# A recurrent graph network on one core: another order of the products in each step, preparation and results spread over more steps

## The chip, the cores and the metric

The kernel runs on one core of a Trainium2 chip. The core has a matrix engine (TensorE, PE in the rows), a vector engine (VectorE, DVE), an engine for activation functions (ScalarE, ACT), a general engine (GpSimd, POOL) and a queue engine that issues most transfers (SyncE, SP). Each of them works through its own list of instructions in order and waits on semaphores for the others. The metric is the device time of one execution in microseconds (us). Before the change it is 417.29 us, the median of 3 runs (417.1 to 417.9).

## The reference

`x` holds 32 graphs of 256 nodes with 128 features, `adj` a 256x256 adjacency matrix of zeros and ones for each, `nodemask` a mask of nodes. The input is normalised over the features and clipped at zero, goes through five layers that share one GRU cell, is masked and added to `x`:

```python
h = jnp.maximum(_layernorm(x, axis=-1), 0.0)
A = (adj != 0).astype(x.dtype)
for l in range(5):
    m = jnp.einsum('bnd,de->bne', h, weight[l])
    agg = jnp.einsum('bij,bid->bjd', A, m)
    gi = agg @ w_ih.T + b_ih;  gh = h @ w_hh.T + b_hh     # three gates of 128 each: r, z, n
    r = sigmoid(i_r + h_r);  z = sigmoid(i_z + h_z)
    n = tanh(i_n + r * h_n)
    h = (1.0 - z) * n + z * h
return x + h * mask[..., None]
```

## The kernel before

Two graphs are one pair, so that a tile has 128 features as partitions and 512 nodes as columns. There are 16 pairs in 4 groups of 4, and 5 layers: 80 steps, numbered k = 0 to 79. A group goes through all its layers before the next group starts: steps 0 to 19 are group 0, 20 to 39 group 1, and so on. Four pairs take turns, so a pair's new state is needed again only four steps later.

Numbers are split into two fp16 parts, a high part and the rest (`hi`, `lo`), and each product of two split tiles is three matmuls. `VT` holds the product of a layer's weight with `w_ih`, so the aggregate is formed from the state directly. A step of a pair is this:

- PE: `aggregate(k)` forms the aggregate of the next step (k+1) from `hN`, the state with nodes as partitions, and `A`, in eight matmuls of 256 columns into `p_agg`. The gates take eighteen matmuls of 512 columns. Nine multiply the pair's own state `hT` by `WT` (into `p_r`, `p_hn`, `p_z`), nine the aggregate `agg` by `VT` (into `p_r`, `p_z`, `p_in`). `p_r` and `p_z` add up both kinds.
- ACT, in this order in step k: the tanh of step k-1 (L484), the sigmoid of r (L527), the high part of the next aggregate (L533), the high part of the new state of step k-1 (L540), the sigmoid of z (L546).
- DVE: `sums(k-1)` adds `p_in` to r*h_n (L715), `minus_n` (L698) and `new_state` (L706) form the new state of step k-1, then r*h_n of step k (L781, "t" below) and the low part of the next aggregate (L674).
- POOL: the low part of the new state (L845) and z*h (L853, "zh").
- SP: the transposing transfer that makes `hN` of the new `hT`.

There is one bank each for `p_r`, `p_z`, `p_hn` and `p_in`. So the first matmul into `p_r` waits until the sigmoid of the step before has read it (`s_r`), the first into `p_z` for the sigmoid of z (`s_z`), that into `p_hn` for t (`s_t`), that into `p_in` for the sums (`s_u`). The products of the aggregate wait for its low part (`s_agglo`).

Beside these steps stand two kinds of other work. Preparation turns the input of a later pair into its first state, in stages that `prepared(k, stage)` places: statistics of `x` (L746), moments (L660 to L666), rstd and shift on POOL (L819, L822), the normalised state on ACT (L503), its parts (L519, L813), a transfer that makes `hT`, the adjacency tile (L682) and the fp32 state `h` (`first_sum`, L690). One pair is prepared at a time, every four steps, stage 0 in steps 4, 8, 12 and 16 of a group; the first four pairs are prepared in steps -4 to 0. Results are written for each pair after its last layer: DVE adds the two parts (L625) and masks them (L633), POOL adds `x` (L806), SP writes; before the change all in step k+3 for a pair whose last step is k. The last four pairs end in another way: step 76 goes through POOL (L831, L836, L806), steps 77 to 79 are transposed back by PE and finished by DVE (L649).

Weights and biases are set up before step 0 and in the first steps. `mask_t` and the biases come from a transposed tile of PE (L601 to L605). `prepared` before the change gives a step and a buffer for a stage, and for later groups an optional second stage number is used instead (`later`). The order of the work of each engine is written out by hand in its `step(k)`.

Of the kernel before, what the change touches and what calls it, by code (L numbers as in the profile page):

```python
# [26 lines left out]
EARLY = 1  # L27
LAST_SPLIT = STEPS - DIRECT - 1
EPS = 1e-5

# [6 lines left out]
def gnn_program(nc, x, adj, nodemask, weight, w_ih, w_hh, b_ih, b_hh, out):  # L37
# [6 lines left out]
    with ctx:  # L44
# [168 lines left out]
        def end_count(k):  # L213

            return k - GLAST * (group(k) + 1)

        def first(k):

            return real(k) and k % GSTEPS < GP
# [26 lines left out]
        def _(sp):  # L246
# [19 lines left out]
            def first_parts(k):  # L266

                if p := prepared(k, 2):
                    q, _ = p
                    wait(sp, s_h0lo, q + 1)  # L270
                    wait(sp, s_ht0, 16 * q)
                    to_features(q).then_inc(s_ht0, 16)

            def step(k):
                if k >= -1 and (p := prepared(k, 0)):
                    load_adj(*p)
                    if GP <= k < STEPS - GSTEPS - GP:
                        load_x(p[0] + 1)
                first_parts(k)
                if split(k - 1):  # L280
                    o, w = k - 1, (k - 1) % 2
                    wait(sp, s_lo, o + 1)
                    wait(sp, s_hn[w], 16 * half(o))
                    to_nodes(slot(o)).then_inc(s_hn[w], 16)
                if -PREP + 1 < k < -1 and (p := prepared(k, 0)):
                    load_adj(*p)
                if k == 0:
                    load_x(GP)
                if end(k - 3) and split(k - 3) and k - 3 != LAST_SPLIT:
                    o, w = k - 3, (k - 3) % 2  # L290
                    e = end_count(o)
                    wait(sp, s_y, e + 1)
                    sp.dma_start(out_v[slot(o)], y[w].rearrange("p (c d) -> p c d", c=CH)
                                 ).then_inc(s_out[w], 16)
                for i, (o, c0, c1) in enumerate(LAST):
                    if o == k - 2:
                        wait(sp, s_yd, i + 1)
                        sp.dma_start(out_v[slot(o), :, c0:c1, :], y_last[o - (STEPS - DIRECT)][:, c0:c1, :]
                                     ).then_inc(s_out_last[i], 16)
# [17 lines left out]
        def _(pe):  # L317
# [71 lines left out]
            def step(k):  # L389
# [11 lines left out]
                if real(k):  # L401
# [19 lines left out]
                    wait(pe, s_r, k)  # L421
                    products(p_r, 0, WT, (hi, lo), True, False)
                    wait(pe, s_agglo, k + 1)
                    products(p_r, 0, V, (ahi, alo), False, True).then_inc(s_pr, 1)
                    wait(pe, s_t, k)
                    products(p_hn, 2, WT, (hi, lo), True, True).then_inc(s_phn, 1)
                    aggregate(k)
                    if k == 0:
                        pe.wait_ge(s_bias, 1)
                    if k == STEPS - 1:  # L430
# [8 lines left out]
                        return  # L439
                    wait(pe, s_z, k)  # L440
                    products(p_z, 1, WT, (hi, lo), True, False)
                    products(p_z, 1, V, (ahi, alo), False, True).then_inc(s_pz, 1)
# [10 lines left out]
        def _(act):  # L453
# [41 lines left out]
            def first_state(k, part):  # L495

                if p := prepared(k, 0 if part == 0 and k >= GP else 1):
                    q, w = p
                    if part == 0:
                        wait(act, s_shift, q + 1)  # L500
                        wait(act, s_h0lo, before(q))
                    for c in range(2 * part, 2 * part + 2):
                        t = nc.scalar.activation(h0[w][:, c, :], xs[:, q, c, :], ACT.Relu,  # L503
                                                 bias=shift[w][:, c:c + 1], scale=rstd[w][:, c:c + 1])
                    if part == 1:
                        t.then_inc(s_x0, 1)

            def step(k):
                if k < 0:
                    setup(k)  # L510
                if real(k - 1):
                    for i, cols in cuts(k - 1):
                        candidate(k - 1, i, cols)
                    if k == STEPS:
                        last_gate(1)
                if p := prepared(k, 2):
                    q, w = p
                    wait(act, s_x0, q + 1)
                    nc.scalar.activation(hN[:, q, 0, :, :], h0[w][:, :, :], ACT.Copy).then_inc(s_h0hi, 1)  # L519
# [42 lines left out]
        def _(dve):  # L562
# [8 lines left out]
            def setup(k):  # L571
# [9 lines left out]
                if k == -PREP + 1:  # L581
# [16 lines left out]
                    assert own[0] == OWN_TOP  # L598
                if k == -1:
                    dve.wait_ge(s_pe_setup, 8)  # L600
# [16 lines left out]
            def result_parts(k):  # L617

                if end(k - 3) and k - 3 < LAST_SPLIT:
                    o, w = k - 3, (k - 3) % 2  # L620
                    e = end_count(o)
                    wait(dve, s_hn[w], 16 * (half(o) + 1))
                    wait(dve, s_out[w], 16 * half(e))
                    parts = hN[:, slot(o), :, :, :].rearrange("p t c d -> p t (c d)")
                    nc.vector.tensor_tensor(y[w], parts[:, 0, :], parts[:, 1, :], ALU.add).then_inc(s_ysum, 1)  # L625

            def masked(k):

                if end(k - 3) and k - 3 < LAST_SPLIT:
                    o, w = k - 3, (k - 3) % 2  # L630
                    wait(dve, s_ysum, end_count(o) + 1)
# [23 lines left out]
            def moments_of(k):  # L655

                if p := prepared(k, 0):
                    q, w = p
# [18 lines left out]
            def adjacency_tile(k):  # L677

                if p := prepared(k, 1 if k < GP else 2):
                    q, w = p  # L680
# [48 lines left out]
            def step(k):  # L729
# [19 lines left out]
                if k == -PREP + 2:  # L749
# [3 lines left out]
                    nc.vector.scalar_tensor_tensor(VT[:, 0, 1, :], p_v[0], scales[:, 0:1], VT[:, 0, 0, :],  # L753
                                                   ALU.mult, ALU.subtract).then_inc(s_weights, 1)
                if k < 0:
                    moments_of(k)
                if k > 0:
                    setup(k)
                result_parts(k)
                direct_result(k)  # L760
                if k >= GP:
                    adjacency_tile(k)
                    first_sum(k)
                if real(k - 1):
                    minus_n(k, *cuts(k - 1)[0])
                if k >= 0:
                    moments_of(k)
                masked(k)
                if k <= 0:
                    setup(k)  # L770
# [24 lines left out]
        def _(pool):  # L795
# [13 lines left out]
            def step(k):  # L809
                if p := prepared(k, 2):  # L810
                    q, w = p
                    wait(pool, s_h0hi, q + 1)
                    nc.gpsimd.tensor_tensor(hN[:, q, 1, :, :], h0[w][:, :, :], hN[:, q, 0, :, :], ALU.subtract  # L813
                                            ).then_inc(s_h0lo, 1)
                if p := prepared(k, 0):
                    q, w = p
# [6 lines left out]
                                            ).then_inc(s_shift, 1)  # L823
                if end(k - 3) and split(k - 3) and k - 3 != LAST_SPLIT:
                    residual(k - 3)
                if k == LAST_SPLIT + 2:
# [50 lines left out]
```

## Time and profile before

| what | value |
|---|---|
| runs, median (lowest to highest) | 417.29 us (417.1 to 417.9) |
| the profiled execution | 415.39 us |
| its span, first to last instruction | 413.6 us |
| PE matmuls busy | 392.9 us, 95% of the span |
| DVE busy | 344.2 us, 83% |
| ACT busy | 305.3 us, 74% |
| POOL busy | 251.7 us, 61% |

The span leaves out some 1.8 us of the execution's time that lie outside the first and the last instruction. Matmuls are pipelined: a record of 0.38 us overlaps the next one, which starts 0.21 to 0.22 us later, so the time that a run of matmuls costs is read from start to start. "Idle before, releaser" in square brackets is how long an engine had stood still ahead of an instruction and what let it go on.

### The profile page before, as it was taken

Reading aid. Unit: us, or ns where it says so; the run is one execution under the profiler, and the core shown is the slowest. Engines: PE = TensorE matmul, PEld = TensorE weight load, DVE = VectorE, ACT = ScalarE, POOL = GpSimd, SP = SyncE. Lnnn points to the kernel's source line nnn. Section 1 sums busy time; section 2 is a strip of 40 time slices with the busy share of each in tenths; the row PEclk is TensorE's granted clock in tenths of the full one; section 3 lists DMA queues with packets and bytes.
Section 4 is the critical chain, followed back from the end, with each engine's and each line's share of the span. In section 5 each row is a group of like instructions: output and inputs, shape, how many; then the busy total and the mean of one; then the engine's idle time right before and its main releaser. Section 6 shows DMA issues by size and latency. Waiting matters only on the chain.

```text
span 413.6 us, 6634 instructions
## 1 busy us (share of the span) xinstructions
PE 392.9 (95%) x2125; PEld 209.2 (51%) x2125; DVE 344.2 (83%) x656; ACT 305.3 (74%) x490; POOL 251.7 (61%) x228
## 2 busy tenths in 40 slices
PE   4779999899999999999999999999999999999993
PEld 3335555455545555555545555555554555555552
DVE  5999888788899888888899888788899867776677
ACT  4766878587866877887867797878777777677662
POOL 2645656465678655575678666665568754445544
PEclk9999999999999999999999999999999999999998
DMA  7743555464644665554535555456435433322243
GB/s 217 196 92 53 135 83 138 65 141 80 140 88 105 157 94 131 78 128 78 140 63 120 122 120 123 105 134 95 102 77 104 101 53 68 61 51 53 51 53 101
DMA packets 125135, 42.35 MB, mean 102 GB/s; under 512 B 99046, under 2 KB 125100, under 8 KB 125100
## 3 DMA queue, kind: packets, MB, share of 16 engines
q1 hardware_dynamic: 123680, 41.24, 48.1%
q10 hardware_dynamic: 1420, 0.69, 0.6%
q8 instruction: 17, 0.28, 0.3%
q14 instruction: 18, 0.15, 0.1%
HBM read 13.34 MB, written 4.19 MB: 42 GB/s over the span
## 4 chain that ended last, share of the span: by engine, by line
PE 59%; issue 12%; POOL 10%; DVE 10%; DMA 4%; ACT 4%; DVEq 0%; POOLq 0%; ACTq 0%
PE p_agg L385 11%; PE p_z L412 5%; PE p_z L411 5%; PE p_z L410 5%; PE p_r L410 5%; PE p_r L412 5%; PE p_r L411 5%; POOL zh L853 5%; POOL hT L845 4%; DMA hT<-hN 3%; PE p_hn L412 3%; PE p_hn L410 3%; PE p_hn L411 3%; PE p_in L412 2%; PE p_in L411 2%
## 5 line engine op out<-in xcount | busy, mean ns | idle before, releaser
L845 POOL TENSOR_TENSOR hT<-h,hT 128x512 f16<-128x512 f32 x77 | 89.1, 1157 | 105.7 <-ACT hT L540 105.7
L853 POOL TENSOR_TENSOR zh<-z,h 128x512 f32<-128x512 f32 (+1 forms) x81 | 108.3, 1336 | 3.0 <-ACT z L492 1.9
L385 PE MATMUL p_agg<-A,hN 128*128 128x256 f16 x640 | 82.9, 273 | 0.2 <-POOL hN L813 0.2
L385 PEld LDWEIGHTS p_agg<-A,hN 128*128 128x128 f16 x640 | 62.5, 98 | 24.9 <-POOL hN L813 0.7
L533 ACT ACTIVATE agg<-p_agg 128x512 f16<-128x512 f32 x80 | 47.7, 596 | 32.3 <-PE p_agg L385 31.9
L715 DVE TENSOR_TENSOR ru<-ru,p_in 128x512 f32<-128x512 f32 (+1 forms) x81 | 54.6, 675 | 14.2 <-PE p_in L412 14.0
L546 ACT ACTIVATE z<-p_z,bias_z,scales 128x512 f32<-128x512 f32 x79 | 60.9, 770 | 6.0 <-PE p_z L412 6.0
L540 ACT ACTIVATE hT<-h 128x512 f16<-128x512 f32 x77 | 48.3, 627 | 19.4 <-DVE h L706 17.6
L527 ACT ACTIVATE ru<-p_r,bias_r,scales 128x512 f32<-128x512 f32 x80 | 60.8, 760 | 0.2 <-PE p_r L412 0.2
L781 DVE SCALAR_TENSOR_TENSOR ru<-p_hn,bias_hn,ru 128x512 f32<-128x512 f32 x80 | 59.2, 740 | 0.5 <-ACT ru L527 0.5
L674 DVE TENSOR_TENSOR agg<-p_agg,agg 128x512 f16<-128x512 f32 x80 | 54.3, 678 | 0.0
L698 DVE SCALAR_TENSOR_TENSOR p_y<-z,p_y 128x512 f32<-128x512 f32 x38 | 26.3, 692 | 20.6 <-ACT p_y L484 20.6
L484 ACT ACTIVATE p_y<-ru,bias,scales 128x512 f32<-128x512 f32 x38 | 29.5, 777 | 15.2 <-DVE ru L715 15.2
L484 ACT ACTIVATE p_s<-ru,bias,scales 128x512 f32<-128x512 f32 x38 | 29.5, 777 | 14.8 <-DVE ru L715 14.8
L410 PE MATMUL p_r<-agg,VT 128*128 128x512 f16 x80 | 30.4, 380 | 6.0 <-DVE agg L674 6.0
L698 DVE SCALAR_TENSOR_TENSOR p_s<-z,p_s 128x512 f32<-128x512 f32 x38 | 26.3, 692 | 9.9 <-ACT p_s L484 8.3
L410 PE MATMUL p_r<-hT,WT 128*128 128x512 f16 x80 | 30.3, 379 | 2.1 <-DMA hT<-hN 1.5
L819 POOL TENSOR_TENSOR rstd<-var_s,minus_half 128x4 f32<-128x4 f32 x16 | 16.7, 1041 | 22.9 <-DVE minus_mean L666 22.9
L410 PE MATMUL p_in<-agg,VT 128*128 128x512 f16 x80 | 30.3, 379 | 0.1
L412 PE MATMUL p_hn<-hT,WT 128*128 128x512 f16 x80 | 30.3, 379 | 0.0
L410 PE MATMUL p_hn<-hT,WT 128*128 128x512 f16 x80 | 30.3, 379 | 0.0
L411 PE MATMUL p_r<-agg,VT 128*128 128x512 f16 x80 | 30.3, 379 | 0.0
(136 smaller groups left out, 767.5 us busy)
## 6 DMA issues: line engine op xcount, KB each, us to landing
adj_in<-in_adj SPq DMA_DIRECT2D x16, 512.0 KB, 4.1
xs<-in_x SPq DMA_DIRECT2D x14, 256.0 KB, 4.3
out<-adj_in SPq DMA_DIRECT2D x14, 256.0 KB, 2.5
hN<-hT SPq DMA_TRANSPOSE x77, 3.1
xs<-in_x SPq DMA_DIRECT2D x1, 512.0 KB, 3.8
h<-in_L_gnn_weight SPq DMA_DIRECT2D x1, 320.0 KB, 5.1
hT<-hN SPq DMA_TRANSPOSE x16, 3.1
out<-adj_in ACTq DMA_DIRECT2D x1, 256.0 KB, 2.4
```

The lines of the kernel that those rows point to most:

```text
L385: t = nc.tensor.matmul(p_agg[w][:, b * N:(b + 1) * N], hN[:, pair, part, 2 * b + hf, :], A[:, pair, 2 * b + hf, :], start=(m == 0), stop=( ...
L410: nc.tensor.matmul(out, table[:, 0, c:c + D], m[0], start=start, stop=False)
L411: nc.tensor.matmul(out, table[:, 0, c:c + D], m[1], start=False, stop=False)
L412: return nc.tensor.matmul(out, table[:, 1, c:c + D], m[0], start=False, stop=stop)
L484: nc.scalar.activation(n_home(o)[:, cols], ru[o % 2][:, cols], ACT.Tanh, bias=bias[:, 2:3], scale=scales[:, 2:3]).then_inc(s_n, 1)
L527: nc.scalar.activation(ru[k % 2][:, :], p_r[:, :], ACT.Sigmoid, bias=bias_r[:, :], scale=scales[:, 2:3]).then_inc(s_r, 1)
L546: nc.scalar.activation(z[k % 2][:, :], p_z[:, :], ACT.Sigmoid, bias=bias_z[:, :], scale=scales[:, 2:3]).then_inc(s_z, 1)
L674: nc.vector.tensor_tensor(agg[w][:, 1, :], p_agg[w][:, :], agg[w][:, 0, :], ALU.subtract).then_inc(s_agglo, 1)
L715: nc.vector.tensor_tensor(ru[w][:, cols], ru[w][:, cols], p_in[:, cols], ALU.add).then_inc(s_u, 1)
L781: nc.vector.scalar_tensor_tensor(ru[k % 2][:, :], p_hn[:, :], bias_hn[:, :], ru[k % 2][:, :], ALU.add, ALU.mult).then_inc(s_t, 1)
L845: nc.gpsimd.tensor_tensor(hT[:, pair, 1, :], h[:, pair, :], hT[:, pair, 0, :], ALU.subtract).then_inc(s_lo, 1)
L853: nc.gpsimd.tensor_tensor(zh[k % 2][:, cols], z[k % 2][:, cols], h[:, slot(k), cols], ALU.mult).then_inc(s_zh, 1)
```

## The change

Five things change.

1. PE: in each step the nine products of the own state come first (`p_r`, `p_hn`, `p_z`), then the aggregate's for `p_r`, the next aggregate, the aggregate's for `p_z` and for `p_in`. The last step (79) keeps its own tail.
2. Preparation of the later pairs is spread: moments, rstd, shift and the first half of the normalised state one step later than the statistics, its second half another step later, the parts and the transfer of `hT` at stage 3.
3. `first_sum` of these pairs goes from DVE to POOL, two steps after the transfer was issued.
4. Results of a pair: the sum and the mask are put into steps of their own (`SUM_AT`, `MASK_AT`), the addition of `x` and the transfer one step after the mask.
5. The masks and biases (L601 to L605) are computed in step -2, ahead of the moments of that step, where they stood in step -1.

```diff
+SUM_AT = (19, 21, 23, 31)
+MASK_AT = (20, 22, 27, 35)
...
+        def ending(k, at):
+
+            return next((o for o in range(LAST_SPLIT) if end(o) and k == GSTEPS * group(o) + at[o % GP]), None)
...
             def first_parts(k):
 
-                if p := prepared(k, 2):
+                if p := prepared(k, 2, 3):
...
-                if end(k - 3) and split(k - 3) and k - 3 != LAST_SPLIT:
-                    o, w = k - 3, (k - 3) % 2
-                    e = end_count(o)
-                    wait(sp, s_y, e + 1)
+                if (o := ending(k - 1, MASK_AT)) is not None:
+                    w = o % 2
+                    wait(sp, s_y, end_count(o) + 1)
...
                     wait(pe, s_r, k)
                     products(p_r, 0, WT, (hi, lo), True, False)
+                    wait(pe, s_t, k)
+                    products(p_hn, 2, WT, (hi, lo), True, True).then_inc(s_phn, 1)
+                    if k == 0:
+                        pe.wait_ge(s_bias, 1)
+                    if k < STEPS - 1:
+                        wait(pe, s_z, k)
+                        products(p_z, 1, WT, (hi, lo), True, False)
                     wait(pe, s_agglo, k + 1)
                     products(p_r, 0, V, (ahi, alo), False, True).then_inc(s_pr, 1)
-                    wait(pe, s_t, k)
-                    products(p_hn, 2, WT, (hi, lo), True, True).then_inc(s_phn, 1)
                     aggregate(k)
-                    if k == 0:
-                        pe.wait_ge(s_bias, 1)
...
-                    wait(pe, s_z, k)
-                    products(p_z, 1, WT, (hi, lo), True, False)
                     products(p_z, 1, V, (ahi, alo), False, True).then_inc(s_pz, 1)
...
             def first_state(k, part):
 
-                if p := prepared(k, 0 if part == 0 and k >= GP else 1):
+                if p := prepared(k, 1, 1 + part):
...
-                if k == -1:
+                if k == -PREP + 2:
                     dve.wait_ge(s_pe_setup, 8)
                     nc.vector.tensor_scalar(mask_t[:, :], p_z[:, 0:64], 1.0 / S_H, None, ALU.mult)
...
             def result_parts(k):
 
-                if end(k - 3) and k - 3 < LAST_SPLIT:
-                    o, w = k - 3, (k - 3) % 2
+                if (o := ending(k, SUM_AT)) is not None:
+                    w = o % 2
...
             def masked(k):
 
-                if end(k - 3) and k - 3 < LAST_SPLIT:
-                    o, w = k - 3, (k - 3) % 2
+                if (o := ending(k, MASK_AT)) is not None:
+                    w = o % 2
...
             def moments_of(k):
 
-                if p := prepared(k, 0):
+                if p := prepared(k, 0, 1):
...
+                    setup(k)
                 if k < 0:
                     moments_of(k)
                 if k > 0:
                     setup(k)
                 result_parts(k)
+                masked(k)
                 direct_result(k)
                 if k >= GP:
+                    moments_of(k)
                     adjacency_tile(k)
-                    first_sum(k)
                 if real(k - 1):
                     minus_n(k, *cuts(k - 1)[0])
-                if k >= 0:
-                    moments_of(k)
-                masked(k)
-                if k <= 0:
+                if k <= 0 and k != -PREP + 2:
                     setup(k)
...
             def step(k):
-                if p := prepared(k, 2):
+                if k >= GP and (p := prepared(k, 3, 5)):
+                    q, _ = p
+                    wait(pool, s_ht0, 16 * (q + 1))
+                    nc.gpsimd.tensor_tensor(h[:, q, :], hT[:, q, 0, :], hT[:, q, 1, :], ALU.add).then_inc(s_h0, 1)
+                if p := prepared(k, 2, 3):
...
-                if end(k - 3) and split(k - 3) and k - 3 != LAST_SPLIT:
-                    residual(k - 3)
+                if (o := ending(k - 1, MASK_AT)) is not None:
+                    residual(o)
```

PE's list in a step of the first group. `hT,WT` are products of the own state, `agg,VT` those of the aggregate, `A,hN` is the next step's aggregate. Before:

```order
L412 MATMUL p_r<-hT,WT 128x512
L410 MATMUL p_r<-agg,VT 128x512
L411 MATMUL p_r<-agg,VT 128x512
L412 MATMUL p_r<-agg,VT 128x512
L410 MATMUL p_hn<-hT,WT 128x512
L411 MATMUL p_hn<-hT,WT 128x512
L412 MATMUL p_hn<-hT,WT 128x512
L385 MATMUL p_agg<-A,hN 128x256 x8
L410 MATMUL p_z<-hT,WT 128x512
L411 MATMUL p_z<-hT,WT 128x512
L412 MATMUL p_z<-hT,WT 128x512
L410 MATMUL p_z<-agg,VT 128x512
```

And now:

```order
L417 MATMUL p_r<-hT,WT 128x512
L415 MATMUL p_hn<-hT,WT 128x512
L416 MATMUL p_hn<-hT,WT 128x512
L417 MATMUL p_hn<-hT,WT 128x512
L415 MATMUL p_z<-hT,WT 128x512
L416 MATMUL p_z<-hT,WT 128x512
L417 MATMUL p_z<-hT,WT 128x512
L415 MATMUL p_r<-agg,VT 128x512
L416 MATMUL p_r<-agg,VT 128x512
L417 MATMUL p_r<-agg,VT 128x512
L390 MATMUL p_agg<-A,hN 128x256 x8
L415 MATMUL p_z<-agg,VT 128x512
```

The aggregate's products for `p_r` and the next aggregate went behind three (the next aggregate) or six (`p_r`) more products of the own state; `p_hn` and `p_z` begin earlier.

DVE's list at the end of a group, steps 19 and 20 (the numbers are buffers). `adj_in1` is where a result is put together. Before:

```order
L715 TENSOR_TENSOR ru0<-ru0,p_in 128x512
L625 TENSOR_TENSOR adj_in1<-hN 128x512
L690 TENSOR_TENSOR h<-hT 128x512
L698 SCALAR_TENSOR_TENSOR p_y<-z0,p_y 128x512
L633 TENSOR_TENSOR adj_in1<-adj_in1,mask_t 128x512
L706 SCALAR_TENSOR_TENSOR h<-p_y,zh0 128x512
L781 SCALAR_TENSOR_TENSOR ru1<-p_hn,bias_hn,ru1 128x512
L674 TENSOR_TENSOR agg0<-p_agg0,agg0 128x512
```

And now:

```order
L721 TENSOR_TENSOR ru0<-ru0,p_in 128x512
L631 TENSOR_TENSOR adj_in1<-hN 128x512
L704 SCALAR_TENSOR_TENSOR p_y<-z0,p_y 128x512
L712 SCALAR_TENSOR_TENSOR h<-p_y,zh0 128x512
L786 SCALAR_TENSOR_TENSOR ru1<-p_hn,bias_hn,ru1 128x512
L680 TENSOR_TENSOR agg0<-p_agg0,agg0 128x512
L721 TENSOR_TENSOR ru1<-ru1,p_in 128x512
L639 TENSOR_TENSOR adj_in1<-adj_in1,mask_t 128x512
```

`h<-hT` has left DVE and the mask has gone from step 19 to step 20, behind the sums of its step.

DVE's list ahead of step 0, from the low part of the first product table `VT` on. Before:

```order
L753 SCALAR_TENSOR_TENSOR VT<-p_agg1,scales,VT 128x384
L660 BN_AGGR moments0<-stats0 128x2 x4
L664 TENSOR_SCALAR var_s0<-moments0 128x4
L666 TENSOR_SCALAR minus_mean0<-moments0 128x4
L682 TENSOR_SCALAR A<-adj_in1 128x1024
L674 TENSOR_TENSOR agg0<-p_agg0,agg0 128x512
```

And now:

```order
L759 SCALAR_TENSOR_TENSOR VT<-p_agg1,scales,VT 128x384
L607 TENSOR_SCALAR mask_t<-p_z 128x64
L608 COPY bias<-p_z 128x6
L609 TENSOR_TENSOR bias_r<-bias 128x1
L610 TENSOR_TENSOR bias_z<-bias 128x1
L611 TENSOR_SCALAR bias_hn<-bias,scales 128x1
L666 BN_AGGR moments0<-stats0 128x2 x4
L670 TENSOR_SCALAR var_s0<-moments0 128x4
L672 TENSOR_SCALAR minus_mean0<-moments0 128x4
L688 TENSOR_SCALAR A<-adj_in1 128x1024
L680 TENSOR_TENSOR agg0<-p_agg0,agg0 128x512
```

Five short instructions now stand ahead of the moments of the third pair; before, they stood behind the moments of the fourth.

## Rows read from the trace of the kernel before

**Rows 1.** The view of cores: span and granted clock.
```profile
core 0: 413.6 us, clock 0.995
```
**Rows 2.** The waits: who waited for whom, us in total, times, longest.
```profile
PE p_r L410 <- DVE agg L674: 6.0, 7, 1.5
```
**Rows 3.** Windows cut at first products: length, busy (x) of PE, PEld, DVE, ACT, POOL.
```profile
78.05:84.47 6.42, 4.93 (x27) 2.46 (x26) 6.21 (x19) 4.16 (x7) 3.64 (x5) 1.00 0.32 56
...
117.78:123.42 5.64, 4.93 (x27) 2.45 (x26) 5.40 (x10) 4.04 (x7) 5.01 (x4) 1.00 0.41 93
```
**Rows 4.** Timeline of an undisturbed step: start, length, engine, [idle before, releaser].
```profile
386.90 0.38 PE L410 MATMUL p_r<-hT,WT 128*128 128x512 f16 x1
...
388.55 0.76 ACT L527 ACTIVATE ru<-p_r,bias_r,scales 128x512 f32<-128x512 f32 x1
...
389.92 0.60 ACT L533 ACTIVATE agg<-p_agg 128x512 f16<-128x512 f32 x1 [0.61 <-PE p_agg L385]
...
390.41 0.62 ACT L540 ACTIVATE hT<-h 128x512 f16<-128x512 f32 x1
...
391.01 0.38 PE L410 MATMUL p_in<-agg,VT 128*128 128x512 f16 x1
391.11 1.15 POOL L845 TENSOR_TENSOR hT<-h,hT 128x512 f16<-128x512 f32 x1 [2.38 <-ACT hT L540]
391.21 0.78 ACT L546 ACTIVATE z<-p_z,bias_z,scales 128x512 f32<-128x512 f32 x1 [0.18 <-PE p_z L412]
...
391.66 0.38 PE L410 MATMUL p_r<-hT,WT 128*128 128x512 f16 x1
391.86 0.69 DVE L715 TENSOR_TENSOR ru<-ru,p_in 128x512 f32<-128x512 f32 x1 [0.54 <-PE p_in L412]
...
392.58 0.78 ACT L484 ACTIVATE p_y<-ru,bias,scales 128x512 f32<-128x512 f32 x1 [0.59 <-DVE ru L715]
...
393.40 0.70 DVE L698 SCALAR_TENSOR_TENSOR p_y<-z,p_y 128x512 f32<-128x512 f32 x1 [0.85 <-ACT p_y L484]
...
394.13 0.69 DVE L706 SCALAR_TENSOR_TENSOR h<-p_y,zh 128x512 f32<-128x512 f32 x1
...
394.74 0.74 DVE L781 SCALAR_TENSOR_TENSOR ru<-p_hn,bias_hn,ru 128x512 f32<-128x512 f32 x1
...
395.40 0.68 DVE L674 TENSOR_TENSOR agg<-p_agg,agg 128x512 f16<-128x512 f32 x1
```
**Rows 5.** Timeline of DVE in step 19.
```profile
113.83 0.68 DVE L625 TENSOR_TENSOR adj_in<-hN 128x512 f32<-128x512 f16 x1
114.92 1.26 DVE L690 TENSOR_TENSOR h<-hT 128x512 f32<-128x512 f16 x1 [0.41 <-DMA hT<-hN]
...
116.71 0.68 DVE L633 TENSOR_TENSOR adj_in<-adj_in,mask_t 128x512 f32<-128x512 f32 x1
```
**Rows 6.** Timeline of the start, steps -1 to 4.
```profile
18.33 0.21 DVE L601 TENSOR_SCALAR mask_t<-p_z 128x64 f32<-128x64 f32 x1
...
18.92 0.69 DVE L682 TENSOR_SCALAR A<-adj_in 128x1024 f16<-128x1024 f32 x1
...
28.55 0.74 DVE L781 SCALAR_TENSOR_TENSOR ru<-p_hn,bias_hn,ru 128x512 f32<-128x512 f32 x1
...
29.95 0.39 PE L410 MATMUL p_r<-agg,VT 128*128 128x512 f16 x1 [1.48 <-DVE agg L674]
...
40.62 0.39 PE L410 MATMUL p_r<-agg,VT 128*128 128x512 f16 x1 [0.34 <-DVE agg L674]
```
**Rows 7.** Timeline of the last steps, 78 and 79.
```profile
401.40 1.16 POOL L831 TENSOR_TENSOR adj_in<-hN 128x512 f32<-128x512 f16 x1 [3.15 <-DMA hN<-hT]
...
403.89 0.69 DVE L706 SCALAR_TENSOR_TENSOR h<-p_y,zh 128x512 f32<-128x512 f32 x1 [0.19 <-POOL zh L853]
```
**Rows 8.** Timeline: an adjacency tile on DVE beside zh on POOL, step 10.
```profile
69.10 1.27 POOL L853 TENSOR_TENSOR zh<-z,h 128x512 f32<-128x512 f32 x1
...
69.34 1.58 DVE L682 TENSOR_SCALAR A<-adj_in 128x1024 f16<-128x1024 f32 x1
```

More of the change, by code:

```diff
@@ L677, in adjacency_tile @@
             def adjacency_tile(k):
-                if p := prepared(k, 1 if k < GP else 2):
+                if p := prepared(k, 1, 2):
                     q, w = p
@@ L809, in step @@
             def step(k):
-                if p := prepared(k, 2):
+                if k >= GP and (p := prepared(k, 3, 5)):
+                    q, _ = p
+                    wait(pool, s_ht0, 16 * (q + 1))
+                    nc.gpsimd.tensor_tensor(h[:, q, :], hT[:, q, 0, :], hT[:, q, 1, :], ALU.add).then_inc(s_h0, 1)
+                if p := prepared(k, 2, 3):
                     q, w = p
@@ L814, in step @@
                                             ).then_inc(s_h0lo, 1)
-                if p := prepared(k, 0):
+                if p := prepared(k, 0, 1):
                     q, w = p
```

## The prediction

> **What bounds the kernel now.** First the view of cores: the clock stays at 0.995 of full, so no time goes to a slower TensorE [rows 1]. Then the timeline of one undisturbed step, 76, cut at its first product. The next step's first product stands 4.76 us later (391.66 less 386.90) and PE has no idle note in between [rows 4]. So an undisturbed step is as long as its matmuls, and no order of them makes it shorter: 80 x 4.76 = 381 of the 413.6 us. Three products of 512 columns, a triple, cost 0.65 us (391.66 less 391.01); a step has six triples, so the aggregate's eight matmuls cost 4.76 - 6 x 0.65 = 0.86. What can be won is PE's idle time. The waits say that the first product of the aggregate for `p_r` stood idle for DVE's low part seven times [rows 2], and the windows show two of the steps where that happened away from the start: 6.42 us for step 12 and 5.64 us for step 20, with the usual 27 or 28 matmul records in each [rows 3]. Steps 40 and 60 look like step 20 (5.64 and 5.65); all other steps from 5 to 77 take 4.76. Last the start and the end, where chains through several engines set the time [rows 6, 7].
>
> **The margins in a step, before and after.** Times are from the step's first product. Before, DVE's t starts at 394.74 - 386.90 = 7.84, its low part follows 0.66 later (395.40) and ends at some 9.2. The aggregate's first product for `p_r` needs it at 4.76 + 4.76 + 0.65 = 10.17. So DVE may be 1.0 us late, no more.
>
> After, the first nine products take 1.94, `p_r` is complete at 2.58, the aggregate at 3.45, `p_z` at 4.10 as now. An ACT instruction starts 0.20 after the last product (391.01 to 391.21), so:
> - r runs from 2.8 to 3.5 (it ran from 1.65, rows 4), the high part of the aggregate from 3.65, that of the state 0.49 later (390.41 less 389.92), at 4.14 to 4.76, and z at some 4.7 to 5.5. PE wants `p_z` free at 4.76 + 1.29 = 6.05: margin 0.5, where it was above 1.5. This is the tightest new one.
> - DVE: the sums at 4.96, tanh at 5.68, `minus_n` at 6.50 as now. POOL's low part goes from 4.21 to 4.85 (0.08 behind ACT), ends at 6.0, zh at 7.27, so `new_state` starts at 7.35 instead of 7.23 and ends at 8.05. t waits for r of the next step, 4.76 + 3.55 = 8.3, and ends at 9.05. `p_hn` wants that at 9.52 + 0.65 = 10.17: margin 1.1 behind t itself, and 0.25 more before t is touched.
> - The low part ends at 9.7 and is wanted at 9.52 + 1.94 = 11.46: margin 1.75 instead of 1.0.
> So an undisturbed step stays at 4.76, and the wait that showed in rows 2 gets the most room [rows 4].
>
> **The four long steps.** In step 19 DVE does, between its sums and `new_state`, the sum of a result (0.60 start to start), waits 0.41 for the transfer of `hT`, runs `first_sum` (1.26, 1.19 start to start) and the mask (0.60): 2.8 us, of which 0.85 lie in the idle time before `minus_n`. That is 1.95 late against 1.0 allowed, and step 20 is 0.88 long [rows 3 to 5]. Now `first_sum` is on POOL two steps after the transfer's issue, the mask one step later: one instruction of 0.68 per step is left, inside the 0.85. In step 12 the wait was for a late transfer of `hT`; DVE no longer waits for it. I cost these waits at nothing: gain 1.66 + 0.88 + 0.88 + 0.89 = 4.31 us. Next late are the new margins, at least 1.1 on DVE. Bounds: all of it, or 2.0 less if the preparation meets a new margin.
>
> POOL takes over twelve sums of some 1.16 (its low part of the same size, rows 4). It works 1.15 + 1.27 of each 4.76 and so has 2.3 idle. At most two extra pieces meet (this sum and rstd with shift, or the addition of `x`), 2.4 us, which makes the low part late by 0.1. SP issues the same transfers, the low part's 0.64 later; the next aggregate of that pair stands 0.65 later too, so its slack is the same.
>
> **DVE and POOL on one port.** The adjacency tile beside zh took 1.58 and ended 0.55 after zh did (70.92 against 70.37) [rows 8]; POOL's pair of instructions now fills 0.1 to 2.5 of a step, all of DVE's idle time. Waiting for both ends, a tile would end at 7.27 + 0.55 = 7.8, `new_state` at 9.2 instead of 8.05. t then ends 0.25 before it is wanted, and z, behind a late high part of the state, ends 0.2 before. So still no wait, but nearly. The Trainium skill (SBUF — State Buffer, Who interferes with whom) states an exclusive lock: a VectorE instruction with two SBUF inputs or in a two-port mode and a GpSimd one block each other for a whole instruction. The trace agrees, with the 1.58 us just shown. By that rule sums and masks of results are held up as well, and the second rival has what that would cost.
>
> **The start.** The biases (0.59 from 18.33 to 18.92) now stand ahead of the moments of the third pair. Behind these come rstd, shift, the low part of the second pair and its transfer, for which step 1 waits, and ACT's first state of the third, behind which r of step 0 queues. All that is late by d = 0.6. DVE's chain to t of step 1 keeps this d: 28.55 + 0.74 + 0.6 = 29.9. In step 2 PE waited until 29.95 for the low part, with five triples, the aggregate and a setup product still to do; now it waits for t until 29.9, with the same amount to do. Step 4 repeats it: the wait that ended at 40.62 becomes one for t, which stands 0.66 ahead of the low part, 0.6 later [rows 6]. Gain 0.6 less 0.6: nothing. Bounds: +0.9 (no d, or DVE's and POOL's long pieces overlap otherwise: a tile of 1.75 beside zh sits on this chain) and -0.3.
>
> **The end.** POOL's sum for pair 76 waits for the transfer of `hN` until 401.40, zh of step 78 stands behind it and `new_state` behind zh, 0.19 idle at 403.89 [rows 7]. That transfer starts with POOL's low part of step 76, which runs 4.85 instead of 4.21 into its step: 0.63 late (the row at 391.11 is its neighbour one step earlier, and stands the same way). Nothing behind `new_state` has slack, so the end loses 0.63. Bounds 0 and 0.7.
>
> **The sum.** 4.31 + 0.0 - 0.63 = 3.7 us. The profiled execution of 415.39 would become 411.7; the median of the runs is 1.9 above it, and 417.29 less 3.7 is 413.6.
>
> **Rivals.**
> - *The start gains as well.* If zh and DVE's long tile change turns there, or d is smaller, up to 0.9 more: 412.7. For it: the tile's wait is a matter of who comes 0.1 us earlier. Against: both follow z and r of step 0 and move together.
> - *Preparation meets the new margins.* Tiles, sums and masks of results, 12 each, are met by POOL as above. If z or t comes 0.25 beyond its margin in the 12 adjacency steps, that takes back 12 x 0.25 = 3.0: 416.6. For it: margins of 0.2 and 0.25 in such steps. Against: the tile would have to wait for two POOL instructions, while rows 8 show one.
> - *`p_z` in every step, slower.* z has 0.5 us between its end and the first own product for `p_z`, and ACT has two more instructions between r and z in that time. If r, the two parts and z together take longer than in rows 4, every step is longer by the excess, some 75 times. The change turns slower from 3.7/75 = 0.05 us beyond the margin; 0.10 beyond costs 7.5 and gives 421.1. Against: the lengths 0.76, 0.60, 0.62 and 0.78 are the same in all undisturbed steps.
>
> **How the numbers follow.** What can be told from no change is 0.2%, 0.8 us. The forecast 413.6 has 0.70, its own range 412.6 to 414.7. The start's gain has 0.10, preparation 0.12 (0.05 of it still faster, 0.07 the same), `p_z` in every step 0.08. Faster is 0.70 + 0.10 + 0.05 = 0.85, the same 0.07, slower 0.08. The range goes from 412.2 (4.31 + 0.9 and most of the end's loss gone) to 415.8, halfway into the preparation case.
>
> **What would show it.** Right: windows of steps 12, 20, 40 and 60 at 4.76, no idle note on the aggregate's products, z and t ending ahead of the first own products, DVE's 1.26 `first_sum` gone from steps 8 on; step 5 starting at 44.7 as before; POOL's sum for pair 76 4.35 us behind the low part, which is 0.63 later in its step. Wrong: an idle note on `p_hn` or `p_z` in steps 6, 10, 14, 18 of a group (preparation), or in every step with a period above 4.76 (the slower rival); a long step 20, 40 or 60; a first step that starts other than at 15.3.

## The result and the profile after

The changed kernel takes 411.28 us (median; 411.21 to 412.41, 4 executions) where the kernel before, on the same chip, took 417.44 (417.10 to 417.90, one execution more than the three behind 417.29). The ratio is 0.9861, 95% interval 0.9841 to 0.9881. A second measurement on another occasion gave 411.5 (411.06 to 412.76) and 0.9875 (0.9853 to 0.9897). The forecast was 413.6 with a range of 412.2 to 415.8: the direction was right, and the gain of 6.2 us is 2.5 larger than the 3.7 forecast, outside the range.

| | before, first trace | changed |
|---|---|---|
| profiled execution, us | 415.39 | 411.27 |
| span, us | 413.6 | 409.5 |
| first product of step 0 | 15.34 | 15.37 |
| first product of step 5 | 44.74 | 44.81 |
| first product of step 79 | 401.61 | 397.36 |
| from there to the end of the span | 11.9 | 12.1 |

Between the two profiled executions lie 4.1 us, near the 3.7 of the sum. The other 2 us do not stand in this pair of traces at all.

The waits of the changed kernel (engine, line waited for, us in total, times, longest) show where PE still waits. The line of [rows 2] is gone; t (L786) has taken its place twice, in steps 2 and 4:

```profile
PE p_r L415 <- DMA hT<-hN: 2.2, 2, 1.2
...
PE p_hn L415 <- DVE ru L786: 1.2, 2, 0.9
...
PE p_agg L390 <- POOL hN L822: 0.8, 1, 0.8
```

All of these lie in the first 41 us. The windows of steps 12 and 20, which answer to [rows 3], have the length of every other step:

```profile
78.16:82.92 4.76, 4.76 (x28) 2.55 (x27) 4.14 (x10) 3.34 (x6) 2.39 (x2) 1.00 0.66 133
116.20:120.96 4.76, 4.76 (x28) 2.55 (x27) 4.16 (x7) 3.34 (x7) 2.83 (x2) 1.00 0.57 110
```

The timeline of the changed kernel around the start of step 77 answers to [rows 4]. The first own product for `p_z` stands at 388.70, z has ended at 388.10:

```profile
386.31 0.60 ACT L539 ACTIVATE agg<-p_agg 128x512 f16<-128x512 f32 x1
...
386.81 0.62 ACT L546 ACTIVATE hT<-h 128x512 f16<-128x512 f32 x1
...
387.33 0.77 ACT L552 ACTIVATE z<-p_z,bias_z,scales 128x512 f32<-128x512 f32 x1
387.41 0.38 PE L415 MATMUL p_r<-hT,WT 128*128 128x512 f16 x1
387.51 1.16 POOL L854 TENSOR_TENSOR hT<-h,hT 128x512 f16<-128x512 f32 x1 [1.14 <-ACT hT L546]
...
388.70 0.38 PE L415 MATMUL p_z<-hT,WT 128*128 128x512 f16 x1
```

The margin of z is thus 0.6, where 0.5 was worked out, and POOL's low part stands 4.86 into its step (387.51 less 382.65), 0.65 later than before.

### The profile page after: what moved, and what is told of

It reads as the page before. It is cut to its first block, busy times and chain, and to the rows that moved or that the text cites. A ratio compares the mean times of both kernels' runs of the same rounds, so it can differ in the third digit from the quotient of the medians.

```text
span 409.5 us, 6634 instructions
## 1 busy us (share of the span) xinstructions
PE 392.2 (96%) x2125; PEld 209.6 (51%) x2125; DVE 349.8 (85%) x644; ACT 302.5 (74%) x490; POOL 274.9 (67%) x240
## 4 chain that ended last, share of the span: by engine, by line
PE 69%; POOL 10%; issue 9%; DVE 7%; ACT 2%; DMA 1%; DVEq 0%; POOLq 0%
PE p_agg L390 13%; PE p_z L415 6%; PE p_z L417 6%; PE p_r L416 6%; PE p_r L417 6%; PE p_r L415 6%; PE p_z L416 6%; POOL zh L862 5%; POOL hT L854 4%; PE p_hn L415 3%; PE p_hn L416 3%; PE p_hn L417 3%; PE p_in L416 3%; PE p_in L417 3%; PE p_in L415 3%
## 5 line engine op out<-in xcount | busy, mean ns | idle before, releaser
L862 POOL TENSOR_TENSOR zh<-z,h 128x512 f32<-128x512 f32 (+1 forms) x81 | 118.8, 1466 | 3.1 <-ACT z L498 1.9
L533 ACT ACTIVATE ru<-p_r,bias_r,scales 128x512 f32<-128x512 f32 x80 | 62.1, 776 | 63.7 <-PE p_r L417 62.3
L786 DVE SCALAR_TENSOR_TENSOR ru<-p_hn,bias_hn,ru 128x512 f32<-128x512 f32 x80 | 59.9, 749 | 10.7 <-ACT ru L533 10.4
L712 DVE SCALAR_TENSOR_TENSOR h<-p_s,zh 128x512 f32<-128x512 f32 x38 | 26.3, 692 | 8.0 <-POOL zh L862 6.9
L712 DVE SCALAR_TENSOR_TENSOR h<-p_y,zh 128x512 f32<-128x512 f32 x38 | 26.3, 691 | 8.0 <-POOL zh L862 7.5
L415 PE MATMUL p_r<-agg,VT 128*128 128x512 f16 x80 | 30.3, 379 | 0.0
```

What stands on the lines that cost most here:

```text
L415: nc.tensor.matmul(out, table[:, 0, c:c + D], m[0], start=start, stop=False)
L533: nc.scalar.activation(ru[k % 2][:, :], p_r[:, :], ACT.Sigmoid, bias=bias_r[:, :], scale=scales[:, 2:3]).then_inc(s_r, 1)
L786: nc.vector.scalar_tensor_tensor(ru[k % 2][:, :], p_hn[:, :], bias_hn[:, :], ru[k % 2][:, :], ALU.add, ALU.mult).then_inc(s_t, 1)
L862: nc.gpsimd.tensor_tensor(zh[k % 2][:, cols], z[k % 2][:, cols], h[:, slot(k), cols], ALU.mult).then_inc(s_zh, 1)
```

## The experiments

Each was built from one of the two kernels. "Long steps" are those from one first product for `p_r` to the next that are over 4.76 us; steps 0 to 4 and the step 78 (5.19, four transposes of PE at its end) are told apart from them.

**The kernel before, twice more.** No edit.

> The kernel before, unchanged, for a second trace and the clock and span of several executions. Theory A (the trace that the prediction was made from was a favourable one): the executions lie at 417.1 to 417.9 with spans of 415.3 to 416.0, and the 2 us stand in further waits of PE, at places where the first trace had none, at an unchanged clock. Rival B (lower granted clock): the executions of 417 show a clock below 0.99 and the step period above 4.76 in some stretch. Rival C (outside the span): spans of 413.6 and 3.8 us outside it instead of 1.8.

> A third trace of the kernel before. Theory: the steps 12, 20, 40 and 60 are long by 1.66 and 0.88 as always; whatever this execution has over 413.6 us of span stands in one or two further long steps in which DVE's sum of a result waits for the writing transfer, 0.7 each. Rival: no such step, and the extra time stands at the start, at the end or in a longer period.

The first gave 417.28 in the median (416.17 to 418.59, 12 executions), ratio to before 1.0002 (0.9986 to 1.0017). The executions spread more widely than theory A said (417.1 to 417.9). Rivals B and C fail: the mean clock is 0.995 in the second and third trace as in the first, every step that is not long lasts 4.76, and 1.8 us lie outside the span. Taken together, 78 executions of this kernel on all occasions run from 415.19 to 419.06 with a median of 417.0, and two of them are at or below 415.5. The trace that the prediction rests on, 415.39, was of an execution at the very edge. The second and third trace have spans of 415.0 and 415.2. Steps 12, 20, 40 and 60 are long in them as in the first (6.61 and 6.33; 5.64 or 5.65 for the others), and two more are: 23 (5.43 and 5.42) and 62 (5.45 and 5.44). In the third trace step 32 is long too, by 0.13, and the end is 0.4 longer than in the first. The waits of the second trace, against 7 times and 6.0 us in [rows 2]:

```profile
PE p_r L410 <- DVE agg L674: 7.2, 9, 1.7
```

The timeline of DVE, POOL and SP in the second trace leads to the cause. The result's sum (L625) waits for the transfer that empties its buffer:

```profile
124.75 2.19 SPq L249 DMA_TRANSPOSE hN<-hT  x1
...
127.38 0.39 SPq L293 DMA_DIRECT2D out<-adj_in  x1
...
129.41 1.27 POOL L853 TENSOR_TENSOR zh<-z,h 128x512 f32<-128x512 f32 x1
...
130.01 1.22 DVE L625 TENSOR_TENSOR adj_in<-hN 128x512 f32<-128x512 f16 x1 [0.61 <-DMA out<-adj_in]
...
134.34 0.39 PE L410 MATMUL p_r<-agg,VT 128*128 128x512 f16 x1 [0.49 <-DVE agg L674]
```

The same place in the first trace:

```profile
124.65 1.24 SPq L249 DMA_TRANSPOSE hN<-hT  x1
126.33 0.39 SPq L293 DMA_DIRECT2D out<-adj_in  x1
...
129.23 0.68 DVE L625 TENSOR_TENSOR adj_in<-hN 128x512 f32<-128x512 f16 x1
129.31 1.72 POOL L853 TENSOR_TENSOR zh<-z,h 128x512 f32<-128x512 f32 x1
```

SP issues a transposing transfer in 1.24 or, now and then, in up to 2.19 us, and the writing transfer is queued behind it. There are two result buffers, and the sum comes 9.5 us after the one that used its buffer before. In the first trace the writing transfer had landed in time (issued at 126.33, 2.5 from issue to landing); in the second it had not, by 0.61. The third trace shows how narrow this is:

```profile
129.12 1.27 POOL L853 TENSOR_TENSOR zh<-z,h 128x512 f32<-128x512 f32 x1
...
129.21 1.73 DVE L625 TENSOR_TENSOR adj_in<-hN 128x512 f32<-128x512 f16 x1
```

Here no idle note stands on the sum. It begins 0.76 behind DVE's instruction before it (128.45), where it was 0.59 in the first trace (128.64 to 129.23), only 0.17 later. But zh has begun 0.09 before it, and the sum takes 1.73 instead of 0.68. DVE passes its margin, and step 23 grows by 0.66. The transfer was issued at 126.62 and took 2.5 to land, so it landed just ahead of the sum's start at 129.21: a wait too short for a note. Whichever begins first holds the other up: DVE first, 0.68 and 1.72; POOL first, 1.27 and 1.73. So 0.17 us of delay becomes 1.2 us on DVE. The Trainium skill (SBUF — State Buffer, Who interferes with whom) says that a VectorE instruction with two SBUF inputs contends with a GpSimd instruction that reads SBUF, that the shared ports are an exclusive lock, and that the order of issue decides who blocks. The rows just shown agree, with 0.68 against 1.73.

Step 62 has the same cause: the sum of step 61, just ahead of it, waits 0.32 in the second trace and 1.00 in the third:

```profile
DVE adj_in L625 <- DMA out<-adj_in: 1.0, 1, 1.0
```

**A third buffer for results in the kernel before**, `h0[1]`, which is free after the start:

```diff
+        y.append(h0[1][:, :, :].rearrange("p c d -> p (c d)"))
...
-                    wait(dve, s_out[w], 16 * half(e))
+                    wait(dve, s_out[w], 16 * (e // 3))
```

> The kernel before with a third buffer for results, so that DVE's sum of a result waits for the writing transfer of the result three back, not two. Theory (the 2 us that the first trace lacked are waits of that sum for the transfer, which pass the margin of 1.0 us): no DVE wait for a writing transfer, no long step 22, 23, 62, the other long steps (12, 20, 40, 60) stay, median about 415.4, the executions closer together. Rival (something else varies, such as the clock or the landing of hT): median 417.0 and the same scatter as before.

> A second trace of the kernel with a third result buffer. Theory: no wait of DVE for a writing transfer and no long step beside 12, 20, 40 and 60 above 0.1. Rival: further long steps of 0.5 us or more with another releaser.

Median 415.86 (415.48 to 417.34, 12 executions), ratio 0.9986 (0.9971 to 1.0001) against 416.73 for before on that chip. Both traces (415.88 and 415.53) have no wait for a writing transfer and no long step but 12, 20, 40, 60 and, by 0.06 and 0.22, step 32. The wait line is that of [rows 2] again:

```profile
PE p_r L412 <- DVE agg L677: 6.0, 7, 1.5
```

The 0.22 is more than the 0.1 I had allowed, but far from the rival's 0.5; that step is long by 0.13 in the third trace of the kernel before as well. Theory A holds for the traces: the 1.4 us of steps 23 and 62 come from the waits for the writing transfer, together with what POOL then holds up. In the median the third buffer gives 0.9, with an interval that just touches no change, and four of its twelve executions still lie at 416.6 to 417.3. No trace of these four exists, so what lengthens them is open. They show a mean clock of 0.993 or 0.994, the other eight 0.994 to 0.998; the next experiment has a trace in which the clock falls at the start. The slowest of the changed kernel, 412.41 and 412.76, have the lowest clocks of theirs, 0.990 and 0.993. Executions of the kernel before with a mean clock of 0.9925 or less have a median of 418.2 (10 of 64), those above 0.9965 one of 416.5 (14 of 64), so part of the scatter goes with the clock, without showing which causes which.

**Only the order of PE's products.**

```diff
                     products(p_r, 0, WT, (hi, lo), True, False)
-                    wait(pe, s_agglo, k + 1)
-                    products(p_r, 0, V, (ahi, alo), False, True).then_inc(s_pr, 1)
                     wait(pe, s_t, k)
                     products(p_hn, 2, WT, (hi, lo), True, True).then_inc(s_phn, 1)
...
+                    products(p_z, 1, WT, (hi, lo), True, False)
+                    wait(pe, s_agglo, k + 1)
+                    products(p_r, 0, V, (ahi, alo), False, True).then_inc(s_pr, 1)
```

> Only the order of PE's products is changed. Theory (margins): DVE may then be 1.35 us late for t instead of 1.0 for the low part, so steps 20, 40, 60 keep about 0.5 and step 12 about 1.3 of 0.88 and 1.66; start 0.6 earlier because t and not the low part is waited for, end 0.4 later: 1.4 us faster than before by the trace. Rival: the order alone removes the waits (4 us faster).

Median 416.19 (414.6 to 417.83, 12 executions), ratio 0.9973 (0.9953 to 0.9993). The trace is of the slowest of them, 417.83. Steps 20, 40 and 60 are 5.37, 5.38 and 5.38: 0.62 over, 0.5 expected. Step 12 keeps its 1.66 (1.3 expected), and 23 and 42 are long by 0.66 and 0.79. The start went the other way than expected: step 5 starts at 46.0 instead of 44.7, and two things stand there. The own products for `p_z` wait for the biases, which this kernel computes late, and then the granted clock is low, 0.52 in the mean of the window from 19 to 22 us:

```profile
19.09 0.60 PE L410 MATMUL p_z<-hT,WT 128*128 128x512 f16 x1 [2.19 <-DVE bias_hn L606]
```

```profile
19.00:22.00 3.00, 2.91 (x8) 1.18 (x9) 1.76 (x4) 1.61 (x4) 2.32 (x3) 0.52 0.91 226
```

Most of this window lies at the lower of the two levels, 1.2 instead of 2.4 GHz, and the products start 0.43 apart instead of 0.22. The first trace of the kernel before has 1.00 in all of its first 406 us. I had left the wait for the biases out of the expectation. It alone does not explain the late start: the changed kernel with the biases back, below, waits as long (2.28) and starts step 5 at 44.82. How much is the clock's is not shown. The executions fall in two bunches, five at 414.6 to 415.0 and seven at 416.1 to 417.8.

**Everything but the order.** The lines above reversed in the changed kernel.

> Everything but the order of PE's products. Theory (margins): the four long steps go, 4.3 us; the start is 0.6 later, the end unchanged: 3.7 us faster than before by the trace, so about as fast as the whole change. Rival: with the old margin of 1.0 us the adjacency steps or the steps of results wait, and less than 2.5 us is gained.

Median 411.74 (411.48 to 412.18, 4 executions), ratio 0.9867 (0.9844 to 0.9889). No step from 5 to 77 is long. Step 5 starts at 45.3, 0.5 after the first trace of the changed kernel. The low part is waited for again (1.48 in step 2), and the granted clock is 0.50 from 18 to 21 us, so the two are not told apart. The end is 11.8 after step 79's first product, where two traces of the changed kernel have 12.1 and 11.9. The theory holds for the long steps and for the size of the gain: with the other work spread, the medians differ by 0.2 to 0.5 us, which is inside the intervals. The rival, waits at the old margin, does not show.

**Only the results moved**, in the kernel before (`SUM_AT`, `MASK_AT` and `ending` alone):

> The kernel before with only the steps of the results changed (SUM_AT, MASK_AT). Theory: the waits for the writing transfer go (some 1.7 us), the mask leaves step 19, so DVE is 1.35 instead of 1.95 late there and steps 20, 40, 60 keep 0.35 of 0.88; step 12 keeps 1.7: median 417.1 less 1.7 less 1.6, 413.8. Rival: only the long steps matter and the transfers do not, 415.5.

It became slower: 417.7 (417.34 to 418.49), ratio 1.0032 (1.0020 to 1.0044). Both theories missed. Steps 20, 40 and 60 fell to 5.2 and 23 and 62 are short, as expected. But ten steps from 28 to 58 are now 4.98 to 5.38. Without the spread preparation the new places fall on steps that are taken, for instance a result's sum (L630) and `first_sum` (L695) in step 31:

```profile
172.07 1.81 DVE L630 TENSOR_TENSOR adj_in<-hN 128x512 f32<-128x512 f16 x1
173.94 0.69 DVE L695 TENSOR_TENSOR h<-hT 128x512 f32<-128x512 f16 x1
174.55 0.69 DVE L703 SCALAR_TENSOR_TENSOR p_y<-z,p_y 128x512 f32<-128x512 f32 x1
```

In this order DVE is 1.8 + 0.7 - 0.85 late, and step 32 lasts 5.38.

**The changed kernel with the results back at step k+3:**

```diff
-                if (o := ending(k, SUM_AT)) is not None:
-                    w = o % 2
+                if end(k - 3) and k - 3 < LAST_SPLIT:
+                    o, w = k - 3, (k - 3) % 2
```

> The changed kernel with the results back at step k+3. Theory: first_sum and the transfer of hT are gone from DVE, so sum and mask together make it 0.35 late; where the sum also waits 0.6 for the writing transfer beside POOL it is 1.5 to 1.8 late against the new margins of 1.35 (t) and 1.75 (low part): 411.3 to 412.3, with more scatter than the changed kernel. Rival: spreading the results is worth the whole 2 us here too, 413.3.

Median 415.31 (414.94 to 416.86), ratio 0.9971 (0.9958 to 0.9983): 4 us slower than the changed kernel, past the rival's 413.3 too. Steps 21, 41 and 61 are 5.01 or 5.02, steps 23, 43 and 63 are 6.30, 5.56 and 5.56. Ahead of step 23 the sum waits longer for the writing transfer than in the traces of the kernel before:

```profile
128.76 1.51 DVE L631 TENSOR_TENSOR adj_in<-hN 128x512 f32<-128x512 f16 x1 [1.18 <-DMA out<-adj_in]
130.19 0.68 DVE L704 SCALAR_TENSOR_TENSOR p_s<-z,p_s 128x512 f32<-128x512 f32 x1
...
132.79 0.39 PE L415 MATMUL p_hn<-hT,WT 128*128 128x512 f16 x1 [1.35 <-DVE ru L786]
```

That transfer was issued at 124.61, 2.9 us ahead of where the sum would have begun, as in the kernel before, but it took 4.1 to land instead of the usual 2.5. Why is open. It is the only sum of this trace that waits for a transfer. The other long steps come from POOL, where work of the preparation (its parts or `first_sum`) and the addition of `x` now stand ahead of the low part of the state. The low part so begins just ahead of DVE's sum in steps 20, 40, 42, 60 and 62, and the sum takes 1.53 or 1.54 instead of 0.68. In step 42:

```profile
221.52 1.60 POOL L818 TENSOR_TENSOR h<-hT 128x512 f32<-128x512 f16 x1
...
223.09 1.27 POOL L811 TENSOR_TENSOR adj_in<-adj_in,xs 128x512 f32<-128x512 f32 x1
...
224.32 1.15 POOL L854 TENSOR_TENSOR hT<-h,hT 128x512 f16<-128x512 f32 x1
...
224.48 1.53 DVE L631 TENSOR_TENSOR adj_in<-hN 128x512 f32<-128x512 f16 x1
```

I had counted the new margins and DVE's work, but not that work moved to POOL pushes the low part against the sum. The spreading of the results is thus worth about 4 us to the changed kernel, and costs 1 us where the preparation is not spread.

**The biases back in step -1**, in the changed kernel:

> The changed kernel with the masks and biases back in step -1. Theory: d goes, so DVE's chain to t of step 1 is 0.6 us earlier and step 5 starts at 44.2: 0.6 us faster than the changed kernel. Rival: PE's first own products for p_z wait for the biases (ready at 19.0) and pass this on to step 1: no gain or up to 0.5 slower.

Median 410.97 (410.83 to 411.19), ratio 0.9847 (0.9825 to 0.9869). The expectation that step 5 starts at 44.2 missed: 44.82, as in the changed kernel. PE waited 2.28 for the biases ahead of `p_z` in step 0, as the rival said, and step 0 lasts 8.88 instead of 7.51; the granted clock was 0.51 in the window from 21 to 24 us here, so part of the 8.88 is the clock's. Then steps 1 and 2 gave it back.

**Biases back and the old order in steps 0 and 77 to 79:**

```diff
+                    plain = k == 0 or k >= STEPS - 3
...
+                    if plain:
+                        wait(pe, s_agglo, k + 1)
+                        products(p_r, 0, V, (ahi, alo), False, True).then_inc(s_pr, 1)
```

> The changed kernel with the biases back in step -1 and the old order of PE in step 0 and from step 77 on. Theory: step 0 no longer waits for the biases ahead of p_z and d is gone, so step 5 starts at 44.1 to 44.2 instead of 44.8; POOL's low part of step 76 is not delayed by the last steps' order, 0.2 to 0.4 less at the end: 410.2, faster than the changed kernel by 1.0. Rival: t of step 1 hangs on another chain, 410.9 as with the biases alone.

> The changed kernel with the biases back in step -1 and the old order of PE in step 0 and from step 77 on, again, on one chip with the changed kernel. Theory: step 5 starts 0.7 earlier (44.1) and the end is 0.2 shorter: 0.5 to 0.9 below the changed kernel. Rival: 0.1 or less below it, as executions in which the start runs otherwise take it back.

Its counterpart on the second occasion was the changed kernel itself:

> The changed kernel again, on one chip with the next. Theory: no step from 5 to 77 above 4.78, median 411.3, executions within 1.3 us of each other because no wait of PE is near its margin. Rival: scatter of 2 us or more as before the change.

The changed kernel has no step above 4.76 from 5 to 77 again, as expected. Its executions lie 1.7 us apart and not 1.3, short of the rival's 2. The reason given, that no wait is near its margin, is looked at below.

The mixed order took 410.9 (410.42 to 411.07) and 410.66 (410.46 to 410.87), ratios to before 0.9863 (0.9844 to 0.9883) and 0.9848 (0.9830 to 0.9866). The changed kernel beside the second took 411.5 (411.06 to 412.76). Step 5 starts at 44.11 and 44.17, as expected, against 44.81 and 45.05, and the span is 408.6 and 408.7 against 409.5. That is 0.8 us faster than the changed kernel in spans and in medians, and the best of the kernels here, though the intervals of the ratios overlap. All of it stands at the start. The shorter end that both expectations had did not come: 12.0 and 11.9 after step 79's first product, against 12.1 and 11.9.

## Why the prediction was wrong

- **An undisturbed step stays at 4.76: right.** All steps from 5 to 77 are 4.76 in both traces of the changed kernel. z's margin was 0.6 for 0.5, t's start 8.44 for 8.3.
- **The four long steps go, 4.31: right in the trace.** From step 5 to step 79 the changed kernel takes 352.55 us for 356.87, 4.32 less.
- **The start, nothing: right.** d was 0.62 to 0.64: t of step 1 ended at 29.93 (29.9 forecast) and PE waited until 29.99 for it. From the first product of step 0 to that of step 5 it is 29.4 in three traces before and two after. That the biases caused d and that it can be had back was right too, but only together with the old order of step 0, as the two experiments show.
- **The end, 0.63 lost: this term was mis-sized.** No loss shows: from step 79's first product to the end are 11.9, 12.0 and 12.3 in three traces before, 12.1 and 11.9 in two after. POOL's low part is 0.65 later as forecast. The prediction let the landing of the transfer behind it move by as much, but from issue to landing that took 4.3, 4.3 and 4.6 before and 4.0 and 3.7 after. In the first trace of the changed kernel POOL's sum for pair 76 and `new_state` of step 78 came 0.39 later, and 0.2 of that was gone at the end:

```profile
397.54 1.16 POOL L840 TENSOR_TENSOR adj_in<-hN 128x512 f32<-128x512 f16 x1 [2.89 <-DMA hN<-hT]
398.65 1.27 POOL L862 TENSOR_TENSOR zh<-z,h 128x512 f32<-128x512 f32 x1
...
400.03 0.69 DVE L712 SCALAR_TENSOR_TENSOR h<-p_y,zh 128x512 f32<-128x512 f32 x1 [0.58 <-POOL zh L862]
```

- **From the trace to the median: this step failed.** The prediction took the 1.9 us between the profiled execution and the median of the runs as a constant that the change leaves alone. Two further traces show 1.4 of it as steps 23 and 62, lengthened by waits for the writing transfer, and with the change no step there is long. The changed kernel's own median and trace are 0.01 apart, and 0.2 on the second occasion. Put right from the second and third trace, whose spans of 415.0 and 415.2 stand against 409.5 in both traces of the changed kernel, the gain is 5.5 to 5.7 and the median 411.6 to 411.8. Measured are 411.28 and 411.5; the rest is within the interval of the ratio, which as a gain is 5.0 to 6.6 us. Of the 2.3 us between 413.6 and 411.28, 1.4 belong to this step and 0.6 to the end.
- **How the change makes the waits harmless.** It does not do so by giving the transfer more time everywhere. A buffer is asked for again 19 us or more after its last sum instead of 9.5, but the mask and the addition of `x` are later too. In steps 23, 43 and 63 the sum still follows within 0.5 us of the transfer's landing. For step 63 the transfer is issued at 319.28, takes 2.6 to land, and the sum begins 0.1 later:

```profile
319.28 0.39 SPq L298 DMA_DIRECT2D out<-adj_in  x1
...
321.30 0.68 DVE L721 TENSOR_TENSOR ru<-ru,p_in 128x512 f32<-128x512 f32 x1
...
321.98 0.69 DVE L631 TENSOR_TENSOR adj_in<-hN 128x512 f32<-128x512 f16 x1
322.01 1.79 POOL L862 TENSOR_TENSOR zh<-z,h 128x512 f32<-128x512 f32 x1
```

  What has gone is the second piece of DVE's work behind the sum: the mask of this result stands four steps later. By the third trace of the kernel before, a sum that zh holds up takes 1.73; that would make DVE some 1.0 us late here (0.1 and 1.73, less the 0.85 idle; an estimate from these rows), against the prediction's margins of 1.35 for t and 1.75 for the low part. No run shows that case.
- **Long steps as the whole of PE's waits.** The prediction read the windows of one execution and named the waits as seven. In the other traces there are nine.
- **The rivals.** The start gained nothing, so the first did not come true. Neither did preparation at the new margins, and the port did less than I feared: the tile beside zh, 1.58 long in [rows 8], now takes 0.89 or 0.90 in all twelve steps that have one:

```profile
69.51 0.89 DVE L688 TENSOR_SCALAR A<-adj_in 128x1024 f16<-128x1024 f32 x1
69.81 1.71 POOL L862 TENSOR_TENSOR zh<-z,h 128x512 f32<-128x512 f32 x1
```

  I had set it behind both of POOL's instructions. It starts while the low part still runs and gets the port ahead of zh. `p_z` in every step did not slow the period.

## What to carry to other kernels

Where the profiled execution lies at one edge of the measured times, look first for what the others do that it does not, before adding a constant: a wait that is met by 0.1 us in one trace is missed in others. For the sum of step 61 in the first trace the transfer, issued at 313.30, took 3.2 to land, and the sum began at 316.60 without a wait. Give buffers that a slow queue empties room of more than one use, or leave the engine that waits for them nothing else to catch up in that step; a placement works only together with what stands in the steps it moves to (results alone slower by 0.3%, all together faster by 1.4%). Reordering the bottleneck engine's work brought little here; what it bought was room, and the room was not needed once the other engine's work was spread.

## What the runs showed of the hardware

The issue of a transposing transfer on SP takes 1.24 us mostly and 1.7 to 2.6 sometimes (1.77, 1.71 and 2.19 near step 22 in three traces of one kernel), and what is queued behind it moves by as much: the writing transfer was issued at 127.38 instead of 126.33 behind the 2.19. Two instructions of DVE and POOL that begin 0.08 us apart decide by their order who pays: 0.68 and 1.72 us with DVE first, 1.73 and 1.27 with POOL first. TensorE's granted clock was 1.00 throughout step 0 in eleven traces, but 0.50 to 0.52 over 3 us of it in three: with only the order changed, where PE had stood idle for 2.19, with the biases back (2.28), and with everything but the order (1.19). In the low stretch products of 512 columns started 0.43 apart instead of 0.22. A wait of 1.21 at the end of step 0 of the changed kernel had no such fall behind it. The writing transfer took 2.5 us from issue to landing as a rule and 3.2 or 4.1 at times.
